# Where the receptance and value weight loads stand among the slots of a two-layer kernel's DMA queue

**Profiler page.** One profiled execution on the slowest core, in us unless ns is written; L12 is line 12 of the kernel. 1 busy time (PEld: TensorE's weight loads), 2 busy tenths in 40 slices (PEclk: granted clock), 3 DMA queues, 4 the chain that ended last, 5 costly groups with the idle time before them and its releaser, 6 DMA issues.

```text
span 665.8 us, 15842 instructions; the slowest of 8 cores (658.6 to 665.8 us)
## 1 busy us (share of the span) xinstructions
PE 589.6 (89%) x4498; PEld 315.6 (47%) x4584; DVE 516.7 (78%) x1070; ACT 495.2 (74%) x961; POOL 303.8 (46%) x333
## 2 busy tenths in 40 slices
PE   0868999899998999999999999998798999999993
PEld 0434455455565555455565555544443444444441
DVE  3573498999999998998998998996636949767244
ACT  1214689889999999899899899888983485854722
POOL 2564021522522523834844743551216799777013
PEclk9988999999999999999999999999999999999998
DMA  7999998999989989998999996899998536742404
GB/s 155 152 188 164 150 193 127 166 197 169 168 176 173 167 162 190 212 148 165 179 189 160 202 166 141 155 170 308 240 251 236 159 109 227 188 159 86 146 23 158
DMA packets 215412, 114.37 MB, mean 172 GB/s; under 512 B 194080, under 2 KB 197408, under 8 KB 214944
## 3 DMA queue, kind: packets, MB, share of 16 engines
q1 hardware_dynamic: 210208, 98.67, 69.6%
q0 software_dynamic: 5120, 14.68, 15.3%
HBM read 62.99 MB, written 23.59 MB: 130 GB/s over the span
## 4 chain that ended last, share of the span: by engine, by line
PE 40%; ACT 17%; issue 14%; SPq 7%; DMA 7%; DVE 5%; ACTq 3%; POOL 2%; POOLq 2%; DVEq 2%
PE PS L638 16%; ACT Pn L1116 10%; PE PS L829 6%; PE PS L844 5%; DMA wbig<-wqkv 5%; SPq L529 4%; PE PS L815 4%; PE PS L697 4%; ACTq L1099 3%; PE PS L714 2%; DVE sneg L878 2%; SPq L601 2%; PE PS L631 1%; DMA xb<-x_ext 1%; POOLq L1254 1%
## 5 line engine op out<-in xcount | busy, mean ns | idle before, releaser
L878 DVE CUSTOM_DVE_ANT_0 sneg<-PS,mqs 128x640 f32<-128x640 f32 (+1 forms) x272 | 213.7, 811 | 31.2 <-PE PS L697 28.8
L1116 ACT ACTIVATE Pn<-sneg,nm 128x640 bf16<-128x640 f32 (+1 forms) x272 | 220.9, 814 | 22.5 <-DVE nm L878 22.5
L638 PE MATMUL PS<-wbig,xll 128*128 128x512 bf16 x737 | 177.6, 379 | 7.3 <-ACT qEO L1186 1.9
L1290 POOL TENSOR_TENSOR kqnat<-tmpAB 128x512 bf16<-128x512 f32 x74 | 94.5, 1280 | 84.8 <-DVE tmpAB L859 78.3
L638 PEld LDWEIGHTS PS<-wbig,xll 128*128 128x128 bf16 x768 | 69.7, 97 | 86.4 <-issue 13.2
L697 PE MATMUL PS<-kT,qEO 128*128 128x128 bf16 (+3 forms) x637 | 106.3, 272 | 1.2 <-DVE nm L878 0.2
L1260 POOL TENSOR_SCALAR st<-st 128x1 f32<-128x1 f32 x44 | 13.2, 301 | 167.2 <-ACT st L1100 161.5
L714 PE MATMUL PS<-v_nat,PT 128*128 128x64 bf16 x1344 | 61.3, 193 | 16.6 <-DVE nm L878 11.0
L714 PEld LDWEIGHTS PS<-v_nat,PT 128*128 128x128 bf16 x1344 | 53.6, 98 | 35.9 <-issue 21.1
L697 PEld LDWEIGHTS PS<-kT,qEO 128*128 128x128 bf16 x656 | 50.7, 98 | 25.4 <-issue 1.4
L856 DVE TENSOR_TENSOR tmpAB<-PS,sb_tabs 128x512 f32<-128x512 f32 x74 | 50.7, 685 | 15.2 <-PE PS L651 9.8
(11 more groups left out here) (106 smaller groups left out, 943.5 us busy)
## 6 DMA issues: line engine op xcount, KB each, us to landing
xb<-x_ext SPq DMA_DIRECT2D x20, 512.0 KB, 6.2
x2spill<-xb SPq DMA_DIRECT2D x17, 512.0 KB, 5.2
wbig<-wqkv POOLq DMA_DIRECT2D x12, 512.0 KB, 24.8
wbig<-wff SPq DMA_DIRECT2D x12, 512.0 KB, 6.2
kT<-x2spill SPq DMA_DIRECT2D x9, 512.0 KB, 5.6
out<-kT SPq DMA_DIRECT2D x9, 512.0 KB, 2.8
tmpAB<-x2spill SPq DMA_DIRECT2D x7, 512.0 KB, 5.5
v_nat<-x2spill SPq DMA_DIRECT2D x7, 512.0 KB, 5.7
```

The costliest lines, as they stand in the source:

```text
L638: last = pe.matmul(PSf[:, col:col + 512], xlt_part(t, c * 128, 128), wslice(base, c, lo, 512), start=(c == 0), stop=(c == 7))
L878: ve.tensor_tensor_reduce(out=sneg[:, dst + lo:dst + 640], in0=PSf[:, col + lo:col + 640], in1=mqs[:, mcol + lo:mcol + 640], scale=-0.125, ...
L1116: sc.activation(Pn[:, dst + lo:dst + 640], sneg[:, src + lo:src + 640], AF.Exp, bias=nm[:, hc:hc + 1], scale=-1.0, accum_out=rs[:, hc:hc + ...
L1290: gp.tensor_tensor(dst[:, (i % 2) * 512:(i % 2) * 512 + 512], tmpA[:, toff:toff + 512], tmpB[:, toff:toff + 512], ALU.add).then_inc(S["nat ...
```

**Starting point.**

- Time, median of 3 runs: 668.4 us (666.59 to 670.68)
- Time of the profiled execution: 667.43 us
- Span of its slowest core: 665.8 us (cores 658.6 to 665.8)
- Busy, share of the span: TensorE, VectorE, ScalarE, GpSimd: 89%, 78%, 74%, 46%
- DMA, hardware queue: data, share of 16 engines: 98.67 MB, 69.6%
- A weight load wbig<-wff, issue to landing, median: 6.2 us
- Granted clock, mean of a core: 0.985 to 0.991

**Reference program.**

```python
# layer norm without affine; window 512, 16 heads of 64, model width 1024
x = x + layernorm(attention(layernorm(x), w_qkv, w_out))
x = x + layernorm(ffn(layernorm(x), W_r, W_k, W_v, mu_r, mu_k))

def ffn(x, W_r, W_k, W_v, mu_r, mu_k):          # x_prev: x one row earlier
    xr = mu_r * x + (1 - mu_r) * x_prev
    xk = mu_k * x + (1 - mu_k) * x_prev
    r = sigmoid(xr @ W_r.T)                     # receptance
    k = square(relu(xk @ W_k.T))
    return r * (k @ W_v.T)                      # value
```

**Modification.** The four receptance loads stand in slots 312, 316, 320 and 324 (before: 315 to 318), the value loads in 329, 331, 333 and 335 (before: 328 to 331). The key loads keep slots 307 to 310.

```diff
-WF_SLOT = {"wfk": 307, "wfr": 315, "wfv": 328}
-WF_STEP = 1
+WF_SLOT = {"wfk": 307, "wfr": 312, "wfv": 329}
+WF_STEP = {"wfk": 1, "wfr": 4, "wfv": 2}
...
     for what, n in WF_SLOT.items():
         for c in range(4):
-            table[(what, n + WF_STEP * c)] = c
+            table[(what, n + WF_STEP[what] * c)] = c
```

**Estimate beforehand.** The prediction took the SyncE queue, through the reload issued at 502.02 into VectorE, to hold the kernel. The value product's delay, 5.2 - 2.41 - 0.89, leaves 1.9 us more, giving 670.3 us, range 664.5 to 675.5.

**After the run.** Change in run time: +0.83%.

The kernel after takes 673.89 us (median of 11 runs, from 671.99), the kernel before 668.4 us: ratio 1.0083, 95% interval 1.0067 to 1.0099, some 5.5 us slower. The ratio leaves out the slower executions, of 697 us and more (four of 11 after the change, two of 11 before); in those after the change the cores of one die show a lower granted clock. The profiled execution has a span of 670.6 us on its slowest core, the same core 0 as before (665.8 us).

A forecast was written before the change was run, and what follows sets the result against it.

The forecast's parts named there:

- The receptance loads off the path: SyncE queue, slots 312 to 324, first user at slot 334: nothing expected on the path but transposes leaving a little earlier.
- The first value product 5.2 us late: TensorE: last value load issued at about 498.60, behind slot 335's transpose; product begins at 503.84 in place of 498.62.
- VectorE is not held up: VectorE evicts the first value product only at 508.62; the late product would end at about 505.7.
- Taking off 2.41 and 0.89 us of later idle time: TensorE's waits for attention output (512.13) and next block's mix (529.13) absorb part of the 5.2 us, leaving 1.9.
- The way to the other side: SyncE, two loads fewer ahead of slots 331 and 333: reload of 502.02 some 3 us earlier, VectorE's chain too; 665.5 us.

**Why the prediction was right in its direction and too small.**

The change costs 0.83%, 5.5 us (673.89 against 668.4 us); the forecast was 1.9 us slower. The main cause is one load. The last of the four value loads now stands behind the last two attention transposes on SyncE's queue; the first value product waits for it; and behind that product, in TensorE's program order, stand the last two products of attention weights and values, whose buffers GpSimd and VectorE fill again for the second block. With that one load moved, in the kernel before, the ratio is 1.0074 (1.0045 to 1.0103). With the attention products ahead of the value product, and no load put back, it is 1.0009 (0.9991 to 1.0027).

The delay reaches the second block's key products by two ways that end only 1.65 us apart. In the mean over the eight cores TensorE itself comes there 5.2 us later, and it then waits 1.65 us, in place of 0.58, for the mix that GpSimd and VectorE prepare. The run with the attention products ahead shortens both ways, so what each costs without the other was not measured.

- **The receptance loads off the path: right.** With them alone moved the ratio is 0.9993 (0.9976 to 1.0010).
- **The first value product 5.2 us late: right in sum on the slowest core, by luck.** It started 5.15 us late there, and 6.0 us in the mean of the cores. Two errors cancel: the last value load was forecast to be issued at 498.60, with the product 5.24 us behind it. It was issued at 496.71, as the transposes ahead of it were through sooner (the one just ahead took 1.50 us in place of 2.63), and needed 6.62 us to land; the product started 7.06 us behind the issue.
- **"VectorE is not held up": the step that failed.** The forecast said that the late value product would end before VectorE evicts it. It did not look at the attention products that stand behind that product on TensorE. The second of them came at 511.85 in place of 504.09. VectorE waited 6.17 us for the first one's output; GpSimd waited 9.07 us for the second one and began the second block's differences at 512.46 in place of 504.99.
- **Taking off 2.41 and 0.89 us of later idle time: the first came true, the second failed.** The wait of 2.41 us for the attention output is gone, and TensorE, 7.77 us late ahead of it (513.87 against 506.10), was 5.19 us late behind it (517.32 against 512.13). VectorE's output there came only 3.5 us later (its eviction starts at 514.96 in place of 511.44). But the wait for VectorE's mix was not taken off; it grew from 0.89 to 1.65 us. That is 1.65 of the 3.0 us by which the key products' 4.88 us exceed the 1.9 forecast. The other 1.3 us is on TensorE itself, and the slow clock is a part of it.
- **The slow clock was left out.** Behind the stall the granted clock was 0.50, and the two value products took 3.57 and 2.59 us in place of 1.89 each: 1.68 + 0.70 = 2.4 us, between the weights and the second attention product. Together with the 5.15 us this is 7.5 of the 7.76 us by which that attention product came late. Some of it comes back, since the kernel before had a slow stretch behind its wait of 2.41 us (3.36 + 2.15 us for sixteen products, 1.7 us more than at full clock), which is gone with that wait. With the stall filled with idle work the ratio falls from 1.0083 to 1.0053 (1.0033 to 1.0073), and the stretch from the value product to the second block shortens by 2.3 us.
- **What did get absorbed** is 7.47 us late on GpSimd against 4.88 us at the key products: 2.6 us. In the kernel before, VectorE had the rows it needed for that stretch only when a reload landed at 506.93, so its part could not have begun much earlier; its first mix starts at 513.61 in place of 510.77. That this is the whole of the 2.6 us is a reading of the trace and was not tried.
- **The way to the other side, a gain because the queue reaches a later reload sooner: its first half happened and gained nothing.** The queue did reach that reload earlier, by 1.4 us in place of some 3, but the chain no longer ran over it.

One row was also misread. The forecast took VectorE's instruction at 508.62 for the eviction of the first value product; it evicts the second. In the kernel before the first is evicted here:

```profile
503.84 0.68 DVE L1020 TENSOR_TENSOR sneg<-PS,qEO 128x512 f32<-128x512 f32 x1
```

A product that ends at about 505.7, as forecast, comes 1.9 us too late for that. VectorE stood idle for 1.79 us soon after, until the rows of a reload were there, so this misreading alone hid next to nothing.

**What to carry to other kernels.**

When an instruction is made to wait, list what stands behind it in its engine's program order and who waits for that; the late result itself may have the most time to spare. A later idle stretch comes off a delay only as far as the engine that ends it is less late than the one that waits: here a wait of 2.41 us came off, as VectorE ended it 3.5 us late on a TensorE that was 7.8 us late, and one of 0.89 us grew to 1.65. In this kernel loads could be spread out as long as the last of those that one instruction waits for kept its place: with the value loads two slots apart and ending at the old slot it took 0.9984 (0.9965 to 1.0002) of the time.

**What the runs showed of the hardware.**

Idle time of TensorE cost twice here, once as a wait and once as clock behind it: after 7.02 us of standstill the granted clock was 0.50 for 3.57 us and 0.68 for 2.78 us more. After 28 products without a use, which left 1.12 us of waiting, the next eight took 1.89 us. In the kernel before, a standstill of 2.41 us was followed, behind 0.45 us of transposes, by eight products in 3.36 us at a granted clock of 0.54 and eight in 2.15 us at 0.87.

The last value load needed 6.62 us from issue to landing after the change, over which the DMA share was 1.12, and 4.8 us before it, with a share of 0.97 from its issue to TensorE's start. So a load that was issued 1.9 us sooner than forecast fed its product no sooner. Whether the fuller DMA engines are the reason was not tried. In the kernel before, attention transposes of one size held the issuing queue for 1.35 us (at 494.11) and for 4.16 us (at 489.17). The Trainium skill (Perfetto Trace Analysis, section "Per-engine timelines") says that GpSimd, VectorE and ScalarE work strictly in order and that TensorE's reordering is limited, in that it can pull weight loads ahead. The trace agrees: the first attention product behind the stall ran at 507.14, and at 497.22 on the slowest core when its place in the program was ahead of the value product.
